# Residual added by GpSimd's accumulating DMA, with cheaper blur in the opening stretch and a second maker pattern

### What does this kernel compute?

```python
x = x + _L0_conv_ref(_gn(x))                    # separable 5x5 Gaussian blur, reflected borders: x1
x = x + _L1_conv_ref(_gn(x), L1_conv_weight)    # q = round(clip(xs * 128, -127, 127)), 3x3 patches of q,
                                                # out[f] = -sum |q_patch - qw[f]| / 128, 32 filters
```

### What does the change do?

- x1 is stored into the output tensor itself. A unit is evicted into `res` without x1, and eight DMAs a unit, issued by GpSimd, add `res` to the output in HBM (4096 in all); SyncE waits for them and gives `res` back. The loads of x1 and the float32 matmuls that added it are gone.
- The sum of q is kept in one tile, `s_parts`, whose rows hold the first part and the remainder; one bfloat16 matmul a bank adds it to a unit instead of two.
- In the opening stretch VectorE forms the horizontal 5-tap sums of x (`widen`, four operations on 128x2048 float32 for each channel, in memory of feature slots that aren't used yet), and TensorE needs three float32 matmuls a tile instead of six. The border rows of the second channel have a buffer of their own there.
- ScalarE writes x1 in six operations a group (two of them over two tiles) instead of eight. In the opening stretch six tiles, not three, come ahead of the next group's statistics.
- The steps at which the side work is placed move, and there are two maker patterns: 224 D and 64 A for the 55 chunks with preparation (as before, in another order) and 219 D and 69 A for the last nine.

```diff
-        FINISH_AT = 1
-        EVICT_AT = 6
...
+        FINISH_AT = 0
+        EVICT_AT = 9
...
+        S_HI_STEP = 11
...
+            def halo_second_apart(g, p, blurred_before):
+                wait_counted(sync, reflected, 4 * g + 4)
+                if blurred_before is not None:
+                    wait_counted(sync, tile_blurred, blurred_before)
+                load_halo(p, 1, halo_b)
...
-            def unit_rows(rows, k, u, j, s):
-                return rows[bass.ds((k // CHUNKS) * (C * BANDS) + u * (FU * BANDS), FU * BANDS),
-                            bass.ds((k % CHUNKS) * (ROWS * W) + (SETS * j + s) * UNIT_COLS, UNIT_COLS)]
...
-            def load_res(k, u):
-                for j in range(QUAD):
-                    for s in range(SETS):
-                        sync.dma_start(unit_part(u, j, s), unit_rows(x1_rows, k, u, j, s)).then_inc(res_loaded[u % 2], 16)
-
...
+            def give_back(k, u):
+
                 wait_counted(sync, out_stored[u % 2], (UNITS // 2 * k + (u // 2 + 1)) * (16 * QUAD * SETS))
+                sync.sem_inc(res_free, 1)
...
+            def add_unit(k, u):
+
+                wait_counted(pool, sums_free, UNITS * k + (u + 3))
+                for j in range(QUAD):
+                    for s in range(SETS):
+                        at = 32 * j + FU * BANDS * s
+                        rows = out_rows[bass.ds((k // CHUNKS) * (C * BANDS) + u * (FU * BANDS), FU * BANDS),
+                                        bass.ds((k % CHUNKS) * (ROWS * W) + (SETS * j + s) * UNIT_COLS, UNIT_COLS)]
+                        pool.dma_start(rows, res[at:at + FU * BANDS, u % 2, :], accum_op=ALU.add).then_inc(out_stored[u % 2], 16)
...
+            with pool.Fori(0, PREP_CHUNKS) as k:
+                for half in range(2):
+                    g = 2 * k + half + AHEAD
+                    u = half * (UNITS // 2)
+                    reflect(g + 1, 1 - half)
+                    add_unit(k, u)
+                    first_coefs(g + 1, 1 - half, 5 * g + 3)
+                    add_unit(k, u + 1)
+                    second_coefs(g, 5 * g + 6)
+                    add_unit(k, u + 2)
+                    add_unit(k, u + 3)
+            with pool.Fori(PREP_CHUNKS, N_CHUNKS) as k:
+                for u in range(UNITS):
+                    add_unit(k, u)
...
+            def x1_tiles(g, p, n):
+                first, end = X1_TILES[n]
+                if n == 0:
                     act.wait_ge(coefs1_ready, g + 1)
...
+                act.wait_ge(tile_blurred, 8 * g + end)
+                bank = (first + 2) % BLUR_BANKS
+                nc.scalar.activation(xin[:, p, first:end, 2:2 + W], blurred[:, bank:bank + end - first, :], ACT.Identity,
+                                     bias=coef1[:, p, 1:2], scale=coef1[:, p, 0:1], accum_out=x1_part[:, n:n + 1]).then_inc(x1_ready, end - first)
...
-            def evict_unit(unit, u):
+            def evict_unit(unit, u, late):
                 act.wait_ge(unit_done, unit + 1)
-                nc.scalar.activation(res[:, u % 2, :], sums[:, u % 2, :], ACT.Identity, bias=bias[:, u:u + 1]).then_inc(sums_free, 1)
...
+                act.wait_ge(res_free, unit + 1)
+                nc.scalar.activation(res[:, u % 2, :], sums[:, u % 2, :], ACT.Identity, bias=bias[:, int(late), u:u + 1]).then_inc(sums_free, 1)
+
+            def keep_s(k, part):
+                act.wait_ge(s_rest if part else s_summed, k + 1)
+                nc.scalar.activation(s_parts[:, :], blurred[:, 0:2, :].rearrange("p a w -> p (a w)"), ACT.Identity,
+                                     scale=-1.0).then_inc(s_lo_ready if part else s_hi_ready, 1)
...
-                for i in range(3):
-                    x1_tile(g, g % 2, i)
+                for n in range(4):
+                    x1_tiles(g, g % 2, n)
                 x_sum(g + 1, (g + 1) % 2)
                 x_square(g + 1, (g + 1) % 2)
-                for i in range(3, TILES):
-                    x1_tile(g, g % 2, i)
+                for n in range(4, len(X1_TILES)):
+                    x1_tiles(g, g % 2, n)
...
+            def widen(g, p, ch, between):
+
+                rows = slice(ch * BANDS, ch * BANDS + BANDS)
+                part, summed = wide[p][:, rows, :], pair_sum[:, rows, :]
...
+                    ordered()
+                after(nc.vector.tensor_tensor(summed, xin[:, p, rows, 1:1 + W], xin[:, p, rows, 3:3 + W], ALU.add))
+                ordered()
+                after(nc.vector.scalar_tensor_tensor(out=part, in0=summed, scalar=near, in1=xin[:, p, rows, 2:2 + W], op0=ALU.mult, op1=ALU.add))
+                between(0)
+                ordered()
+                after(nc.vector.tensor_tensor(summed, xin[:, p, rows, 0:W], xin[:, p, rows, 4:4 + W], ALU.add))
+                between(1)
+                ordered()
+                after(nc.vector.scalar_tensor_tensor(out=part, in0=summed, scalar=far, in1=part, op0=ALU.mult, op1=ALU.add))
...
             for g in range(AHEAD):
+                widen(g, g % 2, 1, lambda n: copy_sum(g - 1, 2 + n) if g else None)
                 if g:
-                    copy_sum(g - 1, 2)
-                    copy_sum(g - 1, 3)
                     clip_q(g - 1)
+                if g + 1 < AHEAD:
+                    widen(g + 1, (g + 1) % 2, 0, lambda n: None)
                 copy_sum(g + 1, 0)
                 copy_sum(g + 1, 1)
-                make_centre(g + 1, (g + 1) % 2)
+                if g + 1 < AHEAD:
+                    make_deviation(g + 1, (g + 1) % 2)
+                else:
+                    make_centre(AHEAD, AHEAD % 2)
...
+            def first_blur_piece(g, p, n):
...
+                    if band == 0:
+                        pe.wait_ge(wide_ready, 2 * g + i // BANDS + 1)
...
+                    nc.tensor.matmul(dst, blur_m[:, 2, kind, :], wide[p][:, i, :], start=True, stop=False)
+                elif part == 1:
+                    if band == 0:
+                        pe.wait_ge(halo_loaded[i // BANDS], 160 * g + 160)
+                    nc.tensor.matmul(dst, halo_m, (halo_b if i // BANDS else halo)[:, band, :], start=False, stop=False)
+                else:
+                    if i == 0:
+                        pe.wait_ge(centre_ready, g + 1)
+                    nc.tensor.matmul(dst, centre[:, p, :], xin[:, p, i, 2:2 + W], start=False, stop=True).then_inc(tile_blurred, 1)
...
             for g in range(AHEAD):
-                for n in range(6 * TILES):
-                    blur_piece(g, g % 2, n)
-                    if g and n in FIRST_MEANS[2:]:
-                        group_mean(g - 1, FIRST_MEANS.index(n))
-                    if n in FIRST_MEANS[:2]:
-                        group_mean(g + 1, FIRST_MEANS.index(n))
+                for n in range(3 * TILES):
+                    first_blur_piece(g, g % 2, n)
+                    if g and n == 1:
+                        group_mean(g, 1)
+                    if g and n in (4, 6):
+                        group_mean(g - 1, n // 2)
+                    if n == 22:
+                        group_mean(g + 1, 0)
...
             def finish_unit(unit, k, u):
                 pe.wait_ge(s_lo_ready, k + 1)
-                pe.wait_ge(res_loaded[u % 2], (UNITS // 2 * k + (u // 2 + 1)) * (16 * QUAD * SETS))
                 for r in range(RPB):
-                    dst = sums[:, u % 2, r * W:(r + 1) * W]
-                    nc.tensor.matmul(dst, ident_bf[:, :], s_hi[:, r * W:(r + 1) * W], start=False, stop=False)
-                    nc.tensor.matmul(dst, ident_bf[:, :], s_lo[:, r * W:(r + 1) * W], start=False, stop=False)
-                for r in range(RPB):
-                    ins = nc.tensor.matmul(sums[:, u % 2, r * W:(r + 1) * W], ident, res[:, u % 2, r * W:(r + 1) * W], start=False, stop=True)
+                    ins = nc.tensor.matmul(sums[:, u % 2, r * W:(r + 1) * W], take_give[:, 1, :], s_parts[:, r * W:(r + 1) * W],
+                                           start=False, stop=True)
                 ins.then_inc(unit_done, 1)
```

More of the change, by code:

```diff
@@ L37 @@
 UNIT_COLS = RPB * W
[L41 to L48, removed]
+PREP_MAKERS = (
+    "DDDADDDADDDADDDDADDDDADDDADDDADDDADD",
+    "DADDDADDDDDADDDADDDADDDADDDADDDDADDD",
+    "DADDDDDADDDDADDDDADDDADDDADDDADDDADD",
     "DDADDDDDADDDADDDADDDADDDDADDADDDDDAD",
-)
-ORDER = "".join(MAKERS)
-N_D, N_A = ORDER.count("D"), ORDER.count("A")
+    "DDADDDADDDADDDADDDDADDDADDDADDDADDDA",
+    "DDDDADDDADDDDADDDADDDDADDDADDDADDDAD",
+    "DDDDDADDDADDDDDADDDADDDADDDADDDADDDD",
+    "ADDDADDDDDADDDDADDDADDDADDADDDDDADDD",
+)
+LATE_MAKERS = (
+    "DDDADDDADDDADDDDADDDADDDDADDDADDDADD",
+    "DADDDADDDADDDDADDDADDDADDDADDDADDDAD",
+    "DDADDDADDDDADDDADDDADDDADDDADDDDADDD",
+    "ADDDADDDADDDADDDDADDDADDDADDDADDDADD",
+    "DADDDADDDADDDDADDDADDDADDDADDDADDDAD",
+    "DDDADDDADDDADDDADDDADDDDADDDADDDADDD",
+    "ADDDADDDADDDDADDDADDDADDDADDDADDDADD",
+    "DADDDADDDDADDDADDDADDDADDDDADDDADDDA",
+)
 D_SLOTS, A_SLOTS = 4, 2
@@ L61 @@
 BLUR_BANKS = 3
-S_HI, S_LO = 2 * UNITS, 0
```

(197 more changed lines are left out.)

92 lines of the change are left out of this document (37 added, 55 removed).

### What does the profiler show before the change?

The page is one execution under the profiler, slowest core; times in us unless marked ns, Lnnn a source line. Parts: engine busy times, 40 slices in busy tenths (PEclk is TensorE's granted clock), DMA queues, the critical chain, the costliest instruction groups (busy, mean ns, idle before and its releaser), DMA issues.

```text
span 34385.7 us, 749698 instructions
## 1 busy us (share of the span) xinstructions
PE 27483.2 (80%) x321612; PEld 9899.4 (29%) x322188; DVE 32860.9 (96%) x15260; ACT 32276.3 (94%) x7941; POOL 4293.2 (12%) x1677
## 2 busy tenths in 40 slices
PE   7888788888888888888888888888888888766666
PEld 3322222222222223222222222222222222222222
DVE  0699999999999999999999999999999999999999
ACT  3799999999999999999999999999999999999998
POOL 0111111111211111111111111111112111100000
PEclk8999999999999999999999999999999999999999
DMA  2211111111111111111111111111111111111110
GB/s 86 65 43 42 42 46 43 40 48 42 40 49 42 39 47 43 41 45 46 41 45 46 39 42 47 42 42 46 43 42 42 46 42 40 42 23 21 23 24 17
DMA packets 707080, 1450.09 MB, mean 42 GB/s; under 512 B 152852, under 2 KB 284436, under 8 KB 695376
## 3 DMA queue, kind: packets, MB, share of 16 engines
q1 hardware_dynamic: 703568, 1398.34, 15.7%
HBM read 694.03 MB, written 672.14 MB: 40 GB/s over the span
## 4 chain that ended last, share of the span: by engine, by line
DVE 43%; issue 37%; ACT 8%; PE 7%; POOL 3%; DMA 1%; SPq 0%; DVEq 0%; ACTq 0%; POOLq 0%
DVE feat_d L679 42%; ACT feat_a L547 6%; PE sums L782 3%; POOL coef L417 3%; PE blurred L737 2%; POOL spread L417 1%; PE sums L794 1%; ACT xin L464 1%; PE blurred L741 1%; DMA q_scratch<-q_int 1%; PE sums L792 0%; ACT q_int L471 0%; DVE q_int L642 0%; ACT q_int L476 0%; DVEq L678 0%
## 5 line engine op out<-in xcount | busy, mean ns | idle before, releaser
L679 DVE TENSOR_SCALAR feat_d<-xt,qw 128x8224 bf16 x14336 | 32627.6, 2352 | 298.8 <-PE sums L782 291.8
L547 ACT ACTIVATE feat_a<-xt,neg_qw 128x8224 bf16 x4096 | 29048.0, 7159 | 153.5 <-PE sums L782 145.2
L782 PE MATMUL sums<-feat_d,sel 128*32 128x512 bf16 x229376 | 15235.4, 394 | 4405.5 <-DVE feat_d L679 4203.6
L782 PEld LDWEIGHTS sums<-feat_d,sel 128*32 128x32 bf16 x229376 | 5371.3, 98 | 14849.3 <-DVE feat_d L679 8537.5
L782 PE MATMUL sums<-feat_a,sel 128*32 128x512 bf16 x65536 | 4561.1, 400 | 1730.5 <-ACT feat_a L547 1718.0
L737 PE MATMUL blurred<-xin,kept 128*128 128x512 f32 x8192 | 4624.7, 652 | 15.7 <-DVE centre L637 15.7
L417 POOL TENSOR_TENSOR spread<-x_stats,moment 128x1 f32<-128x1 f32 x257 | 708.8, 2758 | 20931.7 <-DVE moment L625 16379.4
L782 PEld LDWEIGHTS sums<-feat_a,sel 128*32 128x32 bf16 x65536 | 1528.6, 99 | 4818.7 <-ACT feat_a L547 3083.6
L737 PEld LDWEIGHTS blurred<-xin,kept 128*128 128x128 f32 x8192 | 1293.0, 192 | 1894.2 <-issue 1863.5
L417 POOL TENSOR_TENSOR coef<-moment,neg_half 128x1 f32<-128x1 f32 x257 | 1611.6, 6271 | 1564.4 <-DVE moment L627 810.6
L496 ACT ACTIVATE res<-sums,bias 128x1024 f32<-128x1024 f32 x512 | 570.0, 1113 | 1117.7 <-PE sums L794 1110.7
(11 more groups left out here) (67 smaller groups left out, 4077.8 us busy)
## 6 DMA issues: line engine op xcount, KB each, us to landing
xin<-x SPq DMA_DIRECT2D x130, 2048.0 KB, 9.3
x_scratch<-xin SPq DMA_DIRECT2D x128, 2048.0 KB, 7.5
res<-x_scratch SPq DMA_DIRECT2D x4096, 64.0 KB, 2.1
out<-res SPq DMA_DIRECT2D x4096, 64.0 KB, 2.0
xt<-q_scratch SPq DMA_DIRECT2D x256, 578.2 KB, 8.8
q_scratch<-q_int SPq DMA_DIRECT2D x256, 514.0 KB, 4.7
halo<-xin SPq DMA_DIRECT2D x2570, 12.0 KB
kept<-consts SPq DMA_DIRECT2D x1, 832.0 KB, 4.6
```

Source lines behind the costliest of these rows:

```text
L547: nc.scalar.activation(feat_a[:, slot, :], xt[:, bass.ds(source + (tap // 3) * QP, FEAT)], ACT.Relu, bias=neg_qw[:, (u * FU + f) * TAPS + ...
L679: nc.vector.tensor_scalar(feat_d[:, slot, :], xt[:, bass.ds(source + (tap // 3) * QP, FEAT)], qw[:, (u * FU + f) * TAPS + tap:(u * FU + f) ...
L782: ins = nc.tensor.matmul(sums[32 * j:32 * j + 32, u % 2, r * W:(r + 1) * W], sel[:, s * (FU + 1) + f, :], feat[:, slot, at:at + W], start= ...
```

### How fast was the old version?

| | |
|---|---|
| time, median of 3 (lowest to highest) | 34299.76 us (34268.5 to 34305.86) |
| profiled execution: time, span | 34387.46 us, 34385.7 us |
| busy: TensorE, VectorE, ScalarE, GpSimd | 80%, 96%, 94%, 12% |
| chain that ended last: VectorE, issue, ScalarE, TensorE, GpSimd | 43%, 37%, 8%, 7%, 3% |
| DMA share in fortieths of the span | 2 tenths, then 1 |

### What did the forecast say?

With preparation, VectorE's features were taken to set the pace, 510 us of a 520 us chunk. The sum was 34300 - 320 (opening) - 140 (closings) - 60 (last nine) + 100 (GpSimd) = 33880, given as 33900 us, range 33650 to 34550.

### Did it help?

Run time went up by 9.3%.

The kernel takes 37475.14 us (median of 4, 37468.52 to 37496.95) instead of 34295.81 us, a ratio of 1.0927 (95% interval 1.0913 to 1.0941). The profiled execution has a span of 37466.8 us, 3081 us more than before.

| stretch | before, us | after, us | difference |
|---|---|---|---|
| up to the first eviction | 1263.5 | 964.9 | -299 |
| 55 chunks with preparation, each | 520.1 | 576.8 | +3120 in all |
| from the first eviction of the ninth-last chunk to the last eviction | 4509.1 | 4761.4 | +252 |
| tail | 7.0 | 13.9 | +7 |

A forecast was written before the change was run, and what follows sets the result against it.

The forecast's parts named there:

- GpSimd's new work: Small GpSimd operations beside VectorE's features: contention counted little for VectorE, about 100 us added in all.
- The rival that the prediction named: A chunk's 64 adding DMAs make VectorE wait 0.25 us each, 1020 us in all, ending near 34800 us; slower: chance 0.27.
- The opening: Stretch before the chunks: fewer blur matmuls and earlier tiles save 18 us in each of 18 groups, about 320 us.
- ScalarE's wait for blurred tiles: In the opening, 370 of 1000 us: mostly vanishes, saving an estimated 23 us a group.
- the 5 us that the forecast had allowed: In the opening, a group's loss because VectorE's wide sums come ahead of the second statistics: about 5 us.
- The shorter closings: In 55 chunks with preparation: may win back half of VectorE's wait for TensorE, 2.5 us a chunk, about 140 us.
- The last nine chunks: With 219 features and 69 ScalarE makers, a chunk takes 502 us: 7 us less each, about 60 us off.

### Why was the prediction wrong?

The forecast was 33900 us, with 100 us for GpSimd's new work; measured were 37475 us, which is slower by 9.3%. **The main cause: the adding DMAs that GpSimd issues are shut out by VectorE's unbroken rows of features, and TensorE waits for what stands behind them.** 131 of the 4096 adds sat on GpSimd for over 80 us (a median of 109 us with preparation), and 128 of them came through as VectorE stood still. With one pause of 0.13 us on VectorE after every fourth feature, and nothing else changed, no add took over 4.9 us and the time fell from 37475 to 34557 us. With SyncE storing the units plainly in place of the adds, so that x1 is lost, it was 34013 us.

The trace of the kernel before had the sign already. Beside the features, 16 GpSimd operations on 128x1 took over 20 us each, this one among them (GpSimd in order of time: start us, duration us):

```profile
26566.47 61.29 POOL L417 TENSOR_TENSOR coef<-moment,neg_half 128x1 f32<-128x1 f32 x1 [7.01 <-DVE moment L627]
```

- *The step that failed* is the price of GpSimd's new work: "the two shut each other out. Features are only 6 ns longer with preparation than without ..., so I count little, about 100 us, for VectorE". It weighed the contention by what it does to VectorE alone. VectorE indeed lost nothing (2357 against 2353 ns a feature); it is GpSimd that loses. The rows had shown that, 193 ns in the opening and 1727 ns beside features, but a mean of 1.7 us says nothing of the longest wait, 61.3 us in the line above. The Trainium skill, page "SBUF — State Buffer", in "SBUF: two separate sides" and "Who interferes with whom", says that GpSimd can't write the descriptors of its DMAs while VectorE runs in a two-port mode, and that DMAs through the hardware queues are immune. The runs agree as to who loses (stuck adds from GpSimd; with SyncE's stores the loss was gone); the mode of a VectorE instruction is not in these traces, so that this lock is the reason is not shown. These sections of the Trainium skill tell of the lock as held for one whole instruction; here an add waited through about 48 in a row, and the measurement decides.
- *The other miss in that step* was to ask only for busy time and not for who waits behind GpSimd. SyncE waited for the adds in the order of its program and issued the border rows of the next blur after them; TensorE works in order, so it stood still for 68 us a chunk, VectorE's four slots filled, and VectorE's pause let the add go. With the border rows loaded ahead of the wait for the last unit's adds, the chunk went from 577 to 542 us, and ScalarE waited for result buffers instead.
- *The rival that the prediction named*, 34800 us from VectorE waiting 0.25 us for each of the DMAs (a price that no row gave), had the sign right and the mechanism wrong. It priced them at 1020 us; with SyncE's stores in their place about 3500 us were gone, and the cost came from 131 long waits rather than 4096 short ones.
- *The opening*, forecast at 320 us less, gave 299 us less (first eviction at 965 instead of 1263 us). A group took about 700 / 15 = 47 us instead of 1000 / 16 = 63 us. The sum came out partly by luck. The forecast let ScalarE's wait for blurred tiles, 23 us a group, mostly vanish; it fell only to 182.8 / 15 = 12 us. Its wait for coefficients grew from 10 to 14 us, about the 5 us that the forecast had allowed. The wait for a store of q, 128.1 / 16 = 8 us a group before, was gone, which the forecast did not have.
- *The shorter closings*, forecast at 140 us in the 55 chunks, gave nothing. With the adds taken out a chunk is 520.6 us against 520.1 us before, and VectorE's wait for slots 224.5 us against 223.2 us. So that wait did not come from the work that was taken out of the closings. (The kernel before took 34387 us in its trace and 34470 us beside the run without adds, so up to about 1.5 us a chunk could be hidden.)
- *The last nine chunks*, forecast at 60 us less, would have gained 97 us (4411.6 against 4509.1 us with the adds taken out). With the adds they lost 252 us, with ScalarE waiting for a free result buffer (259.9 us of 4000).

Left open: why an add sticks that GpSimd begins after standing idle, while those right behind other GpSimd work pass at a feature's end; and why plain stores from GpSimd cost less (36703 us), though with the pauses on VectorE the adding in HBM cost an estimated 1 us a chunk (the 7.9 us by which a chunk is longer than with SyncE's stores, less about 7 us by which the pauses make it longer).

### What carries over to other kernels?

Before a transfer is moved to GpSimd, look at VectorE: if it runs one kind of instruction back to back, GpSimd's issue can be held for a hundred microseconds, however low its busy share; here a short pause on VectorE after every fourth instruction freed it, and transfers issued by SyncE were not held. Read the longest GpSimd operation in the trace, not the mean: before the change the longest was already 61.3 us. Then list what stands behind that transfer in each engine's program, for an in-order engine passes one late semaphore on to work that has nothing to do with it. The sign that such a wait is broken only by its own consequence is an instruction that ends just as the busy engine runs dry, here 0.1 us after VectorE's last feature.

### What was not expected of the hardware?

Adding waits made the kernel faster by 8%: 56 pauses of 0.13 us in a chunk took the adds' longest time from 144 us to 4.9 us. Nor need VectorE pause at all: with the border rows loaded ahead, most of the stuck adds got through at two short VectorE instructions of 0.16 and 0.15 us. The shut-out isn't special to DMAs: in the kernel without adds a border copy of 128x8 on GpSimd took 19.0 us on average, and the longest 158.7 us against a least of 0.19 us (duration in ns, least, median and greatest, 6000 to 28000 us):

```profile
L450 POOL COPY xin<-xin x337: 190/2332/158694, 6076.2 to 27949.9; 128x8 f32<-128x8 f32 x169
```

It cost nothing there: TensorE's wait for border rows was 0.0 us in that window.
